# One-hot slots and bias rows on ScalarE, a scan in pieces and earlier position copies in a two-layer graph network

**Profile.** The page is one execution under the profiler, slowest core; times in us unless marked ns, Lnnn a source line. Parts: engine busy times, 40 slices in busy tenths (PEclk is TensorE's granted clock), DMA queues, the critical chain, the costliest instruction groups (busy, mean ns, idle before and its releaser), DMA issues. The chain is left out here.

```text
span 7240.4 us, 97068 instructions
## 1 busy us (share of the span) xinstructions
PE 4852.0 (67%) x20840; PEld 3356.9 (46%) x20841; DVE 3976.9 (55%) x12260; ACT 1632.5 (23%) x4443; POOL 3592.4 (50%) x3679
## 2 busy tenths in 40 slices
PE   4577777777777777777777746656666666566563
PEld 3344554454455454454445434444444444444442
DVE  8555555565565555555556545555555555555554
ACT  0111111111111111111111113333333333333334
POOL 0445444444544445444544515555555555555553
PEclk9788888888888788888888867877777777777776
DMA  0343334334334334333433533333333333333332
GB/s 32 105 111 108 103 106 109 105 102 113 105 103 112 104 102 115 103 102 108 110 102 102 110 82 83 83 83 83 83 84 82 84 84 82 83 83 84 83 82 72
DMA packets 573021, 682.69 MB, mean 94 GB/s; under 512 B 368278, under 2 KB 404462, under 8 KB 572732
## 3 DMA queue, kind: packets, MB, share of 16 engines
q0 software_dynamic: 175296, 472.19, 24.8%
q1 hardware_dynamic: 382716, 196.39, 10.7%
q10 hardware_dynamic: 14976, 13.69, 0.6%
HBM read 653.36 MB, written 27.66 MB: 94 GB/s over the span
## 5 line engine op out<-in xcount | busy, mean ns | idle before, releaser
L608 POOL DMA_INDIRECT rows<-in_x,picked x1785 | 1771.2, 992 | 1002.4 <-issue 552.4
L1450 POOL DMA_INDIRECT nbr<-nodetab,nbr_idx x1760 | 1665.6, 946 | 1177.6 <-issue 537.1
L641 PE MATMUL bank<-w_edge,feats 128*128 128x258 f32 x3264 | 1192.8, 450 | 554.7 <-DVE unused L997 284.6
L656 PE MATMUL bank<-rows,hot 128*128 128x320 f32 x3570 | 1409.5, 491 | 141.6 <-issue 135.6
L1480 PE MATMUL bank<-nbr,w 128*128 128x258 f32 x3520 | 1242.0, 513 | 234.8 <-ACT w L1526 172.4
L997 DVE SCALAR_TENSOR_TENSOR unused<-bank,a_relu 128x258 bf16<-128x258 f32 x1632 | 688.7, 422 | 1128.7 <-remote 661.8
L1480 PEld LDWEIGHTS bank<-nbr,w 128*128 128x128 f32 x3520 | 851.0, 254 | 505.9 <-ACT w L1526 252.2
L641 PEld LDWEIGHTS bank<-w_edge,feats 128*128 128x128 f32 x3264 | 636.8, 221 | 859.1 <-issue 396.8
L1512 ACT ACTIVATE w<-off,logit 128x128 f32<-128x128 bf16 x1760 | 562.0, 390 | 1682.2 <-DVE logit L1565 1351.3
L656 PEld LDWEIGHTS bank<-rows,hot 128*128 128x128 f32 x3570 | 660.4, 218 | 468.9 <-issue 296.7
L1471 PE MATMUL bank<-ident,w 128*128 128x128 f32 x1760 | 370.0, 346 | 734.4 <-ACT w L1512 489.2
(11 more groups left out here) (316 smaller groups left out, 5249.1 us busy)
## 6 DMA issues: line engine op xcount, KB each, us to landing
feats<-in_edge SPq DMA_DIRECT2D x408, 256.0 KB
rows<-in_edge SPq DMA_DIRECT2D x255, 128.0 KB, 2.6
rows<-in_x,picked POOLq DMA_INDIRECT x1785
nbr<-nodetab,nbr_idx POOLq DMA_INDIRECT x1760
rows<-in_edge SPq DMA_DIRECT2D x153, 160.0 KB
nbr_idx<-nbr_all SPq DMA_DIRECT2D x440, 2.0 KB
nodetab<-tab ACTq DMA_DIRECT2D x52, 129.0 KB
x_blk<-in_x SPq DMA_DIRECT2D x52, 128.0 KB
```

Of the source, the lines that this page charges most:

```text
L608: pool.indirect_dma_start(out=rows[:, STARTS[j] + s, 0:D], out_offset=None, in_=a["x"], in_offset=bass.IndirectOffsetOnAxis(ap=picked[j][: ...
L641: mm(y, feats[:, f0 * P:(f0 + 1) * P], w_edge[:], start=True, stop=False)
L656: ins = mm(S_PS, hot[j % HR][:, s - STARTS[j], :], rows[:, s, :], start=(s == 0), stop=(s == SA - 1), skip_group_check=True)
L1450: pool.indirect_dma_start(out=nbr[:, u * GC + k, :], out_offset=None, in_=nodetab, in_offset=bass.IndirectOffsetOnAxis(ap=nbr_idx[u][:, k: ...
```

**Old kernel.**

| | before |
|---|---|
| time, median of 3 | 7244.18 us |
| profiled execution, its own time | 7242.22 us |
| its span | 7240.4 us |
| mean granted TensorE clock | 0.798 |
| TensorE matmul busy | 4852.0 us (67%) |
| VectorE busy | 3976.9 us (55%) |
| ScalarE busy | 1632.5 us (23%) |
| GpSimd busy | 3592.4 us (50%) |
| busy from 2000 to 3000 us: TensorE, VectorE, ScalarE, GpSimd | 744.85, 560.39, 144.41, 477.82 us |

**Reference program.**

```python
# layer 0
agg = segment_sum(concat([nodes[senders], edges64]) @ W_message, receivers)
h = layer_norm(relu(agg) + nodes, ...)
x1 = layernorm(x + layer_norm(nodes + mlp(h), ...))
# layer 1
h = lrelu(x1 @ w_W + w_b)
edge_h = lrelu(edge_features @ ew_W + ew_b)            # slope 0.2
e_ij = concat([h[tgt], h[nbr], edge_h]) @ a_W + a_b    # one logit per edge
alpha = segment_softmax(e_ij, tgt)
x2 = layernorm(x1 + lrelu(segment_sum(alpha * h[nbr], tgt)))
```

**Change tried.** The bias row is no longer added by a matmul: ScalarE copies it into a bank before the tile's matmul, which adds to it, two tiles ahead. The one-hot `slot` is built by ScalarE in eight pieces of four tiles, as Abs and then Relu, at tiles 20, 22, 24 and 25; VectorE's compare and its helper copy are dropped. The prefix scan becomes four instructions, the product with the mask two. The copies of row positions that GpSimd's writes wait for move from tiles 21 and 29 to tiles 9 and 13.

```diff
@@ TensorE
-                        pe.wait_ge(o["logit_ready"], p * TILES + (kk - EB + 2 + LOG0))
+                        pe.wait_ge(o["seeded"], p * TILES + (kk + 2))
...
-                    mm(y, feats[:, f0 * P:(f0 + 1) * P], w_edge[:], start=True, stop=False)
-                    mm(y, ones_bf[:], b_parts[:], start=False, stop=True).then_inc(o["y_ready"], 1)
+                    mm(y, feats[:, f0 * P:(f0 + 1) * P], w_edge[:], start=False, stop=True, skip_group_check=True
+                       ).then_inc(o["y_ready"], 1)
...
-                            pe.wait_ge(o["slot_ready"], w + 1)
+                            pe.wait_ge(o["slot_ready"], w * SLOT0 + SLOT0)
@@ ScalarE
+                AHEAD = 2
+                def seed(p, kk):
+                    act.wait_ge(o["logit_ready"], p * TILES + (kk - EB + 1 + LOG0))
+                    s.copy(banks[kk % EB][:, 0:D + 2], b_edge[:]).then_inc(o["seeded"], 1)
...
+                def slots(p, c):
+                    if c == 0:
+                        act.wait_ge(o["ranked"], p + 1)
+                        act.wait_ge(o["sorted"], p * U + U)
+                    for t in range(c * EB, (c + 1) * EB):
+                        ins = s.activation(slot[:, t, :], iota_one[:], ACT.Abs, bias=rank[:, t:t + 1], scale=-1.0)
+                    ins.then_inc(o["slot_ready"], 1)
+                    act.wait_ge(o["slot_ready"], p * SLOT0 + (SLOT0 + c * 2 + 1))
+                    near = slot[:, c * EB:(c + 1) * EB, :]
+                    s.activation(near, near, ACT.Relu, bias=1.0, scale=-1.0).then_inc(o["slot_ready"], 1)
...
-                node = {4: take_s, 6: deviation(0), 10: take_h0, 12: layer(0), 15: layer(1), 18: layer(2), 22: deviation(1, 2),
+                node = {4: take_s, 6: deviation(0), 10: take_h0, 12: layer(0), 15: layer(1), 18: layer(2), 21: deviation(1), 23: deviation(2),
...
                     for kk in range(TILES):
+                        seed(p, kk + AHEAD)
...
+                        if kk in (20, 22, 24, 25):
+                            slots(p, (20, 22, 24, 25).index(kk) * 2)
+                            slots(p, (20, 22, 24, 25).index(kk) * 2 + 1)
@@ VectorE
-                        if kk in (21, 29):
-                            place(p, (21, 29).index(kk), e)
+                        if kk in (9, 13):
+                            place(p, (9, 13).index(kk), e)
...
-                        if kk == 12:
-                            scan(p)
-                        if kk == 13:
-                            mask(p)
-                        if kk in (15, 16):
-                            fold_blocks(p, kk - 15)
-                        if kk == 17:
-                            rank_of(p)
-                        if kk == 18:
-                            rank_pairs(p)
-                        if kk == 19:
-                            slots(p)
+                        if 12 <= kk < 16:
+                            scan(p, kk - 12)
+                        if kk in (14, 16):
+                            mask(p, kk // 2 - 7)
+                        if kk in (17, 18):
+                            fold_blocks(p, kk - 17)
+                        if kk == 19:
+                            rank_of(p)
```

More of the change, by code:

```diff
@@ L143, in build @@
         iota_one = sb("iota_one", [P, P])
-        one_up = sb("one_up", [P, P], BF16)
         iota_b = sb("iota_b", [P, NBP], BF16)
@@ L313, in _ @@
                 link(v.tensor_scalar(iota_one[:], iota[:], 1.0, None, ALU.add))
-                link(v.tensor_copy(one_up[:], iota_one[:]))
                 link(v.tensor_tensor(pick[:], ident[:, 0:NB], ident[:, NBP:NBP + NB], ALU.add))
@@ L456, in build @@
             w_edge = sb("w_edge", [P, D + 2], F32, ctx)
-            b_parts = sb("b_parts", [P, D + 2], BF16, ctx)
+            b_edge = sb("b_edge", [P, D + 2], F32, ctx)
             row = {n: sb(f"row_{n}", [P, D], F32, ctx)[:] for n in
@@ L483, in build @@
             hb = sb("hb", [P, TILES, NBP], BF16, ctx)
-            rank = sb("rank", [P, TILES], BF16, ctx)
-            rank_two = sb("rank_two", [P, TILES, 2], BF16, ctx)
+            rank = sb("rank", [P, TILES], F32, ctx)
             key_two = sb("key_two", [P, 3, TILES, 2], BF16, ctx)
@@ L520, in build @@
                 "slot_ready", "tagged_ready", "sorted", "rows_ready", "at_ready", "summed", "hot_ready",
-                "picked_ready", "tot_ready", "base_ready", "rel_ready", "go_ready", "keys_ready", "folded", "packed", "turned", "parts_ready")}
+                "picked_ready", "tot_ready", "base_ready", "rel_ready", "go_ready", "keys_ready", "folded", "packed", "turned", "parts_ready", "seeded", "primed")}
             rows_out = sem("rows_out", ctx)
@@ L530, in build @@
             assert 3 * N2 + P <= 512
-            Y0, LOG0, SUM0 = 2 * EB, EB, NB_SUMS
+            Y0, LOG0, SUM0, SLOT0 = 2 * EB, EB, NB_SUMS, 2 * TILES // EB
             STARTS = [sum(SUMS[:j]) for j in range(NB_SUMS)]
@@ L752, in body @@
                             triangle(p)
+                for b in range(EB):
+                    ins = mm(banks[b][:, 0:D + 2], ones[:], w_edge[:], start=True, stop=True)
+                ins.then_inc(o["primed"], 1)
                 n = count_of(pe)
@@ L843, in body @@
                             narrow(p)
+                        if kk in (20, 22, 24, 25):
+                            slots(p, (20, 22, 24, 25).index(kk) * 2)
+                            slots(p, (20, 22, 24, 25).index(kk) * 2 + 1)
+                act.wait_ge(o["primed"], 1)
+                for kk in range(AHEAD):
+                    seed(0, kk)
                 n = count_of(act)
@@ L865, in _ @@
                 flat = "p t n -> p (t n)"
-                junk, part_f = hot[0][:].rearrange(flat)[:, 0:D], hot[0][:].rearrange(flat)[:, 0:D + 2]
-                b_edge = hot[1][:].rearrange(flat)[:, 0:D + 2]
-                part_bf = unused[:, 0, :]
+                junk = hot[0][:].rearrange(flat)[:, 0:D]
                 link(v.memset(tab[:], 1.0))
@@ L896, in _ @@
                     link(v.tensor_scalar(t[:, D + 1:D + 2], t[:, D:D + 1], -1.0, None, ALU.mult))
[L898 to L904, removed]
                 v.memset(rstd[:], 0.0).then_inc(consts, 1)
@@ L923, in totals, with scan, mask @@
                     v.tensor_tensor(fold[:, :, 0:wide], low, high, ALU.add).then_inc(o["folded" if n < 2 else "tot_ready"], 1)
[L925 to L933, removed]
+                SCANS = tuple(NB * U * n // 4 for n in range(5))
+                def scan(p, n):
+                    if n == 0:
+                        wait_alone(dve, (o["tri_kept"], p + 1))
+                    flat, piece = "p b t -> p (b t)", slice(SCANS[n], SCANS[n + 1])
+                    v.tensor_tensor_scan(upto[:, piece, :].rearrange(flat), keep[:, piece, :].rearrange(flat), hf[:, piece, :].rearrange(flat),
+                                         0.0, ALU.mult, ALU.add).then_inc(o["scanned"], 1)
+                def mask(p, n):
+                    wait_alone(dve, (o["scanned"], p * 4 + (n * 2 + 2)))
+                    piece = slice(SCANS[n * 2], SCANS[n * 2 + 2])
+                    v.tensor_tensor(upto[:, piece, 1:L + 1], upto[:, piece, 1:L + 1], hf[:, piece, 1:L + 1], ALU.mult
+                                    ).then_inc(o["masked"], 1)
                 HALF_NB = NB - NB // 2
@@ L939, in fold_blocks @@
                 def fold_blocks(p, n):
-                    wait_alone(dve, (o["masked"], p * 3 + n + 1))
+                    wait_alone(dve, (o["masked"], p * 4 + n + 2))
                     lo, many, hi = (U * m for m in FOLDS[n])
@@ L945, in rank_of @@
                 def rank_of(p):
[L946 to L959, removed]
+                    wait_alone(dve, (o["masked"], p * 4 + 4))
+                    v.tensor_reduce(rank[:].rearrange("p (u t) -> p u t", u=U),
+                                    upto[:, 0:LEFT * U, 1:L + 1].rearrange("p (b u) t -> p u t b", u=U), AX.X, ALU.add
+                                    ).then_inc(o["ranked"], 1)
                 def key_pairs(p, at):
@@ L1096, in table @@
                     assert count[0] == NDV, count[0]
-                node = {5: add_x, 6: first_norm, 11: residual(0), 14: residual(1), 17: residual(2), 20: out_sum, 21: out_norm, 23: last_norm,
+                node = {5: add_x, 6: first_norm, 11: residual(0), 14: residual(1), 17: residual(2), 20: out_sum, 22: out_norm, 24: last_norm,
                         30: table}
@@ L1153, in _ @@
                 dve.sem_inc(o["summed"], SUM0)
-                dve.sem_inc(o["slot_ready"], 1)
+                dve.sem_inc(o["slot_ready"], SLOT0)
                 dve.sem_inc(nx["s"], 1)
```

**Effect.** New time over old: 1.0074, so slower.

The kernel after the change takes 7292.46 us, the median of 10 runs (7266.85 to 7321.59), against 7239.27 us before (10 runs). The ratio is 1.0074 (95% interval 1.0054 to 1.0094): it is slower by 0.7%. The profiled execution took 7277.9 us at a span of 7276.1 us.

A forecast was written before the change was run, and what follows sets the result against it. No engine was taken as full: VectorE idles 18 us a pass without a local releaser while late gathers run back to back. 3.5 + 7 - 5 = 5.5 us over 51 passes, 280 us, gave 6960 us, range 6650 to 7330.

The forecast's parts named there:

- The early position copies: First stage: gathers start some 20 us sooner, taking perhaps 7 of VectorE's 18 idle us a pass; largest, least certain term.
- Dropping the bias matmuls: TensorE, first stage: 32 pipelined matmuls a pass go, 304 ns each as recorded, half or less real: 3.5 us gained.
- ScalarE's work in the way: ScalarE, first stage: about 29 us a pass added; bias copies TensorE needs queue behind one-hots, about 5 us a pass back.
- The one-hots between tiles 20 and 25: ScalarE: 17 us of one-hots a pass, with the bias copies TensorE needs queued behind them, costing about 5 us.
- The sum of 5.5 us a pass: First stage, 51 passes: 3.5 + 7 - 5 = 5.5 us a pass gained, 280 us in all, giving 6960 us.
- The strongest way to the other side: Earlier gathers free nothing; ScalarE's queue holds bias copies 5 us beyond the matmuls' cost: 7244 + 51 x 3, about 7400 us.

**Why the prediction was wrong.**

The prediction was 6960 us, 280 us less than before; the change made the kernel 0.7% slower, 7292 us.

**The main cause: VectorE's loop is loaded again in every pass.** The change took 17 set-up operations from VectorE and made its loop a little longer (273 instructions a pass in the trace, 269 before). With the loop at its new place in the instruction stream the instruction queue carries 267 packets, 266 of them of 8 KB, in place of 15, and VectorE waits 8.2 us at each turn of the loop, 1.8 before. With 20 small memsets put ahead of the loop, and nothing else changed, the packets fell to 16, the turn to 2.1 us and the time to 6977 us (ratio 0.9668 to the kernel before); this is called the moved kernel below. The reload costs the step from 0.9668 to 1.0074, about 294 us, more than all that the change gains. Exactly how the loop has to lie was not measured; what was shown is that a shift by 20 ends the reloads and a shift of the old loop by 108 starts them. The length alone does not decide: with the one-hots back on VectorE and a shift by 21, a loop of 277 instructions a pass kept to 16 packets.

The steps of the prediction, one by one:

- *The early position copies end the collision of the gather burst with the next pass, 7 us a pass.* The direction was right, the size too large: alone they gave 5.1 us a pass (ratio 0.964). What went of VectorE's idle time was the wait before the node sum (5.4 to 1.3 us a pass); the larger "remote" wait before the logit tiles stayed (12.8 and 12.9 us). TensorE's slow issue, which the prediction did not name, fell from 10.8 to 4.3 us.
- *Dropping the bias matmuls is worth 3.5 us a pass, and ScalarE's work in the way costs 5.* With the matmuls back and the bias copies dropped, the moved kernel was 1.6 us a pass faster (0.9556 against 0.9668). The two terms are not separate: the copies bring a wait that the matmuls did not have, and their difference came out near the 1.5 us lost that the sum held. (The two runs were on two chips; by the bare times the difference is about half of it.)
- *The one-hots between tiles 20 and 25 hold the bias copies back.* Putting them back on VectorE changed nothing in the time (0.9675 against 0.9668), though a wait of 235.4 us in 3000 for edge features appeared there that may hide a small gain. TensorE's wait for bias copies was 17.6 us a pass in the changed kernel, 12.5 us (511.5 / 41) in the moved one and 11.4 us with the one-hots on VectorE. ScalarE itself sat idle for 544.4 us before its copies in the changed kernel, until VectorE had read the bank, and with the early copies alone TensorE waited 598.6 us for VectorE directly; so a good part of this wait is VectorE's, passed on. Most of it is not the one-hots, and close to a third of it in the changed kernel came with the reload and went with it.
- *The sum of 5.5 us a pass, 280 us.* For the work itself it was nearly right, in part by luck: the moved kernel is 240 us faster than the kernel before (0.0332 x 7239), 4.7 us a pass. Of these the early copies gave 5.1 and the bias copies took 1.6; the other 1.2 us (the matmul version at 0.9556 against the early copies alone at 0.964) came with parts that the sum put at nothing, the scan in pieces and the one-hots taken off VectorE, which were not timed apart. **The step that failed is that the terms were complete**: all were work and waits of engines, and none was for the place of a loop's instructions, which was put at nothing without a word and measured 5.8 us a pass, 294 us.
- *The strongest way to the other side, ScalarE's in-order queue, 7400 us.* The 3 us a pass in that sum do not follow from the 5 us named beside it. The end was on that side, a third of the way, but for another reason; with the reload taken away the same queue leaves the kernel 3.3% faster than before.

A reload is not always paid for. In the kernel before, with its loop moved by 108 operations, the same 266 packets and the same 8.2 us at the turn appeared, and the time rose by only 0.46%, 14 us of it set-up: the pass was held up anyway, and VectorE's idle time only changed its place (in three rows, the turn, the logit tiles and the node sum, 1125.9 us before and 1114.4 us after in 3000 us). With the early copies in, the same shift raised the ratio from 0.964 to 1.012, so it was the late gathers' limit that had covered it. So the change freed the pass from one limit and moved its loop into another in the same edit.

**What to carry to other kernels.**

When a change touches a long loop or the set-up ahead of it, compare the instruction queues' packets on the two pages and the idle time of each engine's first operation of a pass: here five packets of 8 KB a pass that were not there before meant that a loop was being loaded again, and 20 small memsets ahead of it ended that. Time the parts of a combined change apart, each with the loop in a good place, or a large gain (here 3.6% from two lines moved) disappears behind a cost that has nothing to do with it. A wait that costs next to nothing beside a longer one can show its cost once the longer one is removed: the same reload was worth some 20 us with the late gathers and over 300 us without them.

**What the runs showed of the hardware.**

In the kernel before TensorE issues slowly in the last part of a long run of gathers, and waits for nothing that the profile shows: it was busy for 4.12 of the 12 us from 2044 to 2056 us, and for 12.35 of the 14 us before, in which gathers ran as well. The timeline of TensorE, from some 11 us after the start of a pass:

```profile
2044.16 1.52 PE L656 MATMUL bank<-rows,hot 128*128 128x320 f32 x4
2046.58 0.29 PE L679 MATMUL bank<-tagged,slot 128*128 128x300 bf16 x1 [0.89 <-issue]
2048.00 0.29 PE L679 MATMUL bank<-tagged,slot 128*128 128x300 bf16 x1 [1.13 <-issue]
2049.42 0.29 PE L679 MATMUL bank<-tagged,slot 128*128 128x300 bf16 x1 [1.13 <-issue]
```

These matmuls belong to one group and wait for nothing between them; a tile earlier four of them took 0.68 us together, here each comes 1.42 us after the other. The granted clock does not explain it: it was 0.77 from 2044 to 2056 us and 0.76 in the 14 us before. No packet of an instruction queue falls into the stretch either. The timeline of GpSimd shows what ran beside them, a gather about every 1.25 us:

```profile
2046.93 0.95 POOL L608 DMA_INDIRECT rows<-in_x,picked  x1 [0.30 <-issue]
2048.18 0.95 POOL L608 DMA_INDIRECT rows<-in_x,picked  x1 [0.30 <-issue]
...
2054.72 0.94 POOL L608 DMA_INDIRECT rows<-in_x,picked  x1 [0.30 <-issue]
```

The slow stretch ends at about 2057.2 us, the last of these gathers at 2055.7 us, and 6.5 us a pass of such idle time went with the early copies. What the gathers and the issue of another engine share was not tested and stays open.
